# Attention's memory and query projections: one exact fp32 product in place of three split ones

**Profiler page.** How to read it: one execution, slowest core, us unless ns; L and a number is a source line. 1 busy time by engine, 2 the same in 40 slices (tenths; PEclk the granted TensorE clock), 3 DMA queues, 4 the chain that set the end, 5 groups by cost and what they waited for, 6 DMA issues and landing times. The chain is left out here.

```text
span 1265.1 us, 20562 instructions
## 1 busy us (share of the span) xinstructions
PE 1014.5 (80%) x5784; PEld 800.9 (63%) x5784; DVE 927.3 (73%) x1824; ACT 692.9 (55%) x1171; POOL 773.4 (61%) x661
## 2 busy tenths in 40 slices
PE   0068988999880779999999999987658997999981
PEld 0047877999870656555565566643347886999960
DVE  5965775666477169999999999999855666666564
ACT  0234533555562388777767776777233543555562
POOL 3725651554564288979898897989315551554564
PEclk9998997999995989999999999999967998999996
DMA  9282224444252000000000000000073223444266
GB/s 320 66 353 90 96 84 118 136 142 142 85 183 87 3 4 2 4 2 5 4 2 4 2 4 2 2 2 2 1 288 146 80 75 115 145 143 139 93 204 219
DMA packets 78953, 113.67 MB, mean 90 GB/s; under 512 B 17664, under 2 KB 66560, under 8 KB 76928
## 3 DMA queue, kind: packets, MB, share of 16 engines
q1 hardware_dynamic: 63696, 74.05, 18.5%
q0 software_dynamic: 13056, 35.80, 7.9%
q10 hardware_dynamic: 2096, 2.52, 0.6%
HBM read 58.50 MB, written 52.84 MB: 88 GB/s over the span
## 5 line engine op out<-in xcount | busy, mean ns | idle before, releaser
L1712 POOL TENSOR_TENSOR at_feat<-at_feat,at_p 128x1024 f32<-128x1024 f32 x132 | 250.7, 1904 | 55.0 <-DVE at_p L1654 37.2
L1318 PE MATMUL at_psS<-at_feat,at_tri 128*128 128x512 f32 x528 | 249.4, 599 | 12.2 <-DVE at_prod L1567 12.1
L1567 DVE TENSOR_TENSOR at_prod<-at_psS,at_qs 128x1024 f32<-128x1024 f32 x132 | 160.1, 1213 | 16.5 <-PE at_psS L1318 16.3
L1583 DVE TENSOR_REDUCE at_y<-at_prod 128x64 f32<-128x1024 f32 x132 | 159.6, 1209 | 0.2
L1318 PEld LDWEIGHTS at_psS<-at_feat,at_tri 128*128 128x128 f32 x528 | 95.0, 191 | 93.3 <-issue 90.6
L1722 POOL TENSOR_TENSOR at_turns<-at_kvs,theta_turns 128x1024 f32<-128x1024 f32 x66 | 130.3, 1975 | 8.7 <-ACT at_kvs L1471 8.7
L1142 POOL DMA_INDIRECT slots_y<-f1wide,f1index x72 | 69.0, 959 | 92.6 <-ACT f1wide L792 53.9
L1142 POOL DMA_INDIRECT slots_y<-f2wide,f2index x72 | 69.7, 968 | 91.2 <-ACT f2wide L792 53.3
L1440 ACT ACTIVATE at_psA<-at_turns 128x512 f32<-128x512 f32 x132 | 79.0, 599 | 74.5 <-DVE at_turns L1575 74.5
L1340 PE MATMUL at_psW<-wchi,at_xh 128*128 128x288 f32 x264 | 88.2, 334 | 33.0 <-ACT at_qs L1433 30.3
L1134 POOL DMA_INDIRECT slots_x<-f2wide,f2slot x64 | 63.9, 998 | 59.3 <-DVE f2slot L914 26.5
(11 more groups left out here) (413 smaller groups left out, 3009.6 us busy)
## 6 DMA issues: line engine op xcount, KB each, us to landing
f1wide<-slots_x SPq DMA_DIRECT2D x72, 129.0 KB, 2.1
f2wide<-slots_x SPq DMA_DIRECT2D x72, 129.0 KB, 2.1
x_all<-in_x SPq DMA_DIRECT2D x8, 512.0 KB, 12.6
f1y_low<-slots_y SPq DMA_DIRECT2D x16, 256.0 KB, 3.0
f1wide<-slots_y SPq DMA_DIRECT2D x16, 256.0 KB, 3.3
f2y_low<-slots_y SPq DMA_DIRECT2D x16, 256.0 KB, 4.1
f2wide<-slots_y SPq DMA_DIRECT2D x16, 256.0 KB, 5.0
out_x<-x_all SPq DMA_DIRECT2D x8, 512.0 KB, 5.3
```

The costliest lines, as they stand in the source:

```text
L1318: ins = pe.matmul(psS[j % 2][:, i * GN:(i + 1) * GN], tri1[:, :], feat[n % 2][:, j * PCOLS + i * GN:j * PCOLS + (i + 1) * GN], start=True, ...
L1567: v.tensor_tensor(shape(prod[j][:, :]), shape(psS[j % 2][:, :]), q.unsqueeze(2).to_broadcast([P, 2, REP, HM]), ALU.mult).then_inc(prod_don ...
L1583: v.tensor_reduce(y[n % 2][:, j * HM:(j + 1) * HM], prod[j][:, :].rearrange("p (c g m) -> p g c m", c=2, m=M), AX.XY, ALU.add).then_inc(su ...
L1712: g.tensor_tensor(f, f, w, ALU.mult).then_inc(v_ready, 1)
```

**Timings so far.**

| what | before |
|---|---|
| median of 3 runs | 1266.7 us |
| the profiled execution: time, span | 1267.12 us, 1265.1 us |
| TensorE matmul busy | 1014.5 us (80%) |
| VectorE busy | 927.3 us (73%) |
| GpSimd busy | 773.4 us (61%) |
| ScalarE busy | 692.9 us (55%) |
| granted TensorE clock, mean | 0.939 |
| stretch 640 to 680 us (attention): PE, DVE, ACT, POOL busy of 40 us | 36.90, 38.40, 29.67, 32.28 us |
| stretch 30 to 60 us (setup): PE, DVE, ACT, POOL busy of 30 us | 0.00, 28.06, 8.36, 23.86 us |

**Task.**

```python
x = x + 0.5 * ffn(layernorm(x)); x = x + attention(layernorm(x)); x = x + 0.5 * ffn(layernorm(x))

def attention(x, W_in, conv_k, ...):               # x: (1, 4096, 256)
    z = x @ W_in
    z_mem, q_raw = z[..., :288], z[..., 288:]      # 256 keys + 32 weights per row; 512 query columns
    z_mem = causal_conv_per_channel(z_mem, conv_k) # 4 taps
    phi = z_mem[..., :256].reshape(b, l, 32, 8, 1) * theta   # 8 angles per key
    p = exp(clip(scale * z_mem[..., 256:], -20, 20) + log_time_weight)
    den, num_re, num_im = cumsum(p), cumsum(p * cos(phi)), cumsum(p * sin(phi))
    out = combine(num_re / den, num_im / den, q_raw)
    return silu(out) @ W_out
```

**Change tried.** The memory and query weights are kept whole in fp32, with no high and low part, and the rows turned by TensorE are copied out of PSUM once, as fp32. Each product of three float32r matmuls becomes one fp32 matmul. The subtraction that made the low rows in attention (`low_in`, VectorE) goes, as do the copies and subtractions that split the two weight matrices in setup (ScalarE, VectorE, GpSimd), two of four margin buffers' memsets, and one of two margin DMAs per group.

```diff
-        for part in ("hi", "lo"):
-            k["wc" + part] = sb(top, "wc" + part, [P, CB * TAPS * MEM], F32R)
-            k["wq" + part] = sb(top, "wq" + part, [P, CB * 2 * QW], F32R)
+        k["wc"] = sb(top, "wc", [P, CB * TAPS * MEM])
+        k["wq"] = sb(top, "wq", [P, CB * 2 * QW])
...
-                for j in range(TAPS):
-                    act.wait_ge(fold_done, j + 1)
-                    act.activation(by_tap(k["wchi"][:, :])[:, :, j, :], by_block(folded[j % 2][:, :]), ACT.Copy).then_inc(tap_hi, 1)
-                act.wait_ge(q_folded, 1)
-                act.activation(k["wqhi"][:, :], qstage[:, :], ACT.Copy).then_inc(q_hi, 1)
...
-                g.wait_ge(q_hi, 1)
-                g.tensor_tensor(k["wqlo"][:, :], qstage[:, :], k["wqhi"][:, :].bitcast(F32), ALU.subtract).then_inc(lo_done, 1)
...
-                for j in range(TAPS + 1):
+                for j in range(TAPS):
+                    tap = convb[:, j * MEM:(j + 1) * MEM].unsqueeze(1).to_broadcast([P, CB, MEM])
                     ch.wait(step)
-                    if j < TAPS:
-                        tap = convb[:, j * MEM:(j + 1) * MEM].unsqueeze(1).to_broadcast([P, CB, MEM])
-                        if j >= 2:
-                            v.wait_ge(tap_lo, j - 1)
-                        v.tensor_tensor(by_block(folded[j % 2][:, :]), by_block(mem[:, :]), tap, ALU.mult).then_inc(fold_done, 1)
+                    v.tensor_tensor(by_tap(k["wc"][:, :])[:, :, j, :], by_block(mem[:, :]), tap, ALU.mult)
                     step = term()
-                    if j:
-                        v.wait_ge(tap_hi, j)
-                        v.tensor_tensor(by_tap(k["wclo"][:, :])[:, :, j - 1, :], by_block(folded[(j - 1) % 2][:, :]),
-                                        by_tap(k["wchi"][:, :].bitcast(F32))[:, :, j - 1, :], ALU.subtract).then_inc(tap_lo, 1)
...
                     for j in range(TAPS):
                         at = cb * XW + column(m, j)
-                        for xp, wp in ((xh, "hi"), (xl, "hi"), (xh, "lo")):
-                            ins = pe.matmul(psW[:, 0:MEM], xp[g % 2][:, at:at + P],
-                                            k["wc" + wp][:, (cb * TAPS + j) * MEM:(cb * TAPS + j + 1) * MEM],
-                                            start=(i == 0), stop=(i == total - 1))
-                            i += 1
+                        ins = pe.matmul(psW[:, 0:MEM], xT[g % 2][:, at:at + P],
+                                        k["wc"][:, (cb * TAPS + j) * MEM:(cb * TAPS + j + 1) * MEM],
+                                        start=(cb == 0 and j == 0), stop=(cb == CB - 1 and j == TAPS - 1))
...
                     for cb in range(CB):
                         at = cb * XW + column(m, TAPS - 1)
-                        for xp, wp in ((xh, "hi"), (xl, "hi"), (xh, "lo")):
-                            ins = pe.matmul(psW[:, :], xp[g % 2][:, at:at + P], k["wq" + wp][:, cb * 2 * QW:(cb + 1) * 2 * QW],
-                                            start=(i == 0), stop=(i == 5))
-                            i += 1
+                        ins = pe.matmul(psW[:, :], xT[g % 2][:, at:at + P], k["wq"][:, cb * 2 * QW:(cb + 1) * 2 * QW],
+                                        start=(cb == 0), stop=(cb == CB - 1))
...
-                def low_in(n):
...
-                    v.tensor_tensor(block_cols(xl[g % 2])[:, cb, cols], psV[:, :], block_cols(xh[g % 2])[:, cb, cols].bitcast(F32),
-                                    ALU.subtract).then_inc(xl_ready, 1)
...
                     product(n, 2)
-                    low_in(n)
                     fraction(n + 2, 2)
```

More of the change, by code:

```diff
@@ L189, in setup @@
         qre, qim = (sb(c, "raw_q" + n, [P, CB * QW]) for n in ("re", "im"))
-        folded = [sb(c, f"mem_tap{i}", [P, CB * MEM]) for i in range(2)]
         convb = sb(c, "conv_rows", [P, TAPS * MEM])
-        qstage = sb(c, "q_stage", [P, CB * 2 * QW])
+        qstage = k["wq"]
         qtmp = sb(c, "q_tmp", [P, CB * 2 * QW])
@@ L198, in setup @@
         x_in = [sem(f"x_in{g}") for g in range(GROUPS)]
-        hi_done, lo_done, fold_done, tap_hi, tap_lo = (sem(n) for n in ("w_hi_done", "w_lo_done", "fold_done", "tap_hi", "tap_lo"))
-        sp_in, sp_exp, consts, q_folded, q_hi = (sem(n) for n in ("softplus_in", "softplus_exp", "consts", "q_folded", "q_hi"))
+        hi_done, lo_done = sem("w_hi_done"), sem("w_lo_done")
+        sp_in, sp_exp, consts = sem("softplus_in"), sem("softplus_exp"), sem("consts")
         g_chain, v_chain = sem("setup_pool_chain"), sem("setup_dve_chain")
@@ L282, in _ @@
                         q = halves[0][1][2 * cb + i]
-                        last = g.tensor_tensor(q, q, halves[1][1][2 * cb + i], op)
-                last.then_inc(q_folded, 1)
+                        g.tensor_tensor(q, q, halves[1][1][2 * cb + i], op)
                 g.wait_ge(raw_in["wr"], 16)
@@ L1249, in attention @@
         xn = sb(c, "at_xn", [P, GT * D])
-        xh, xl = ring("xh", 2, CB * XW, F32R), ring("xl", 2, CB * XW, F32R)
+        xT = ring("xT", 2, CB * XW)
         kvs = sb(c, "at_kvs", [P, SLOTS * MEM])
@@ L1271, in attention @@
         consts, pads = s("consts"), s("pads")
-        xn_ready, xT_ready, xh_ready, xl_ready, margin_in = s("xn_ready"), s("xT_ready"), s("xh_ready"), s("xl_ready"), s("margin_in")
+        xn_ready, xT_ready, xc_ready, margin_in = s("xn_ready"), s("xT_ready"), s("xc_ready"), s("margin_in")
         mem_ready, kv_ready, q_ready, q_copied = s("mem_ready"), s("kv_ready"), s("q_ready"), s("q_copied")
@@ L1326, in project_memory @@
                     if half == 0:
-                        pe.wait_ge(xh_ready, CB * (g + 1))
-                        pe.wait_ge(xl_ready, CB * (g + 1))
+                        pe.wait_ge(xc_ready, CB * (g + 1))
                         if m == 0:
-                            pe.wait_ge(pads, 4)
+                            pe.wait_ge(pads, 2)
                         if g:
-                            pe.wait_ge(margin_in, 32 * g)
+                            pe.wait_ge(margin_in, 16 * g)
                         need(pe, q_copied, m - 2)
                         need(pe, kv_ready, m)
-                    cb, total = half, CB * TAPS * 3
-                    i = half * (total // 2)
+                    cb = half
                     for j in range(TAPS):
                         at = cb * XW + column(m, j)
-                        for xp, wp in ((xh, "hi"), (xl, "hi"), (xh, "lo")):
-                            ins = pe.matmul(psW[:, 0:MEM], xp[g % 2][:, at:at + P],
-                                            k["wc" + wp][:, (cb * TAPS + j) * MEM:(cb * TAPS + j + 1) * MEM],
-                                            start=(i == 0), stop=(i == total - 1))
-                            i += 1
+                        ins = pe.matmul(psW[:, 0:MEM], xT[g % 2][:, at:at + P],
+                                        k["wc"][:, (cb * TAPS + j) * MEM:(cb * TAPS + j + 1) * MEM],
+                                        start=(cb == 0 and j == 0), stop=(cb == CB - 1 and j == TAPS - 1))
                     if half == 1:
@@ L1352, in project_queries @@
                     need(pe, q_copied, m)
-                    i = 0
                     for cb in range(CB):
                         at = cb * XW + column(m, TAPS - 1)
-                        for xp, wp in ((xh, "hi"), (xl, "hi"), (xh, "lo")):
-                            ins = pe.matmul(psW[:, :], xp[g % 2][:, at:at + P], k["wq" + wp][:, cb * 2 * QW:(cb + 1) * 2 * QW],
-                                            start=(i == 0), stop=(i == 5))
-                            i += 1
+                        ins = pe.matmul(psW[:, :], xT[g % 2][:, at:at + P], k["wq"][:, cb * 2 * QW:(cb + 1) * 2 * QW],
+                                        start=(cb == 0), stop=(cb == CB - 1))
                     ins.then_inc(q_ready, 1)
@@ L1381, in transposes @@
                     if cb:
-                        pe.wait_ge(xl_ready, CB * g + cb)
+                        pe.wait_ge(xc_ready, CB * g + cb)
                     for i in range(GT):
@@ L1393, in turn_out @@
                     if 0 <= g < GROUPS and cb < CB:
-                        pe.wait_ge(xl_ready, CB * g + cb + 1)
+                        pe.wait_ge(xc_ready, CB * g + cb + 1)
                     need(pe, yc_ready, turned[m])
@@ L1481, in normalise_tile, with turn_in @@
                                    bias=k["shift"][:, t:t + 1]).then_inc(xn_ready, 1)
-                def high(n):
+                def turn_in(n):
                     g, cb = (n + 8) // TG, (n + 8) % TG
@@ L1491, in high @@
                         act.wait_ge(q_ready, TG * (g - 1))
-                        act.wait_ge(margin_in, 32 * (g - 1))
-                    act.activation(block_cols(xh[g % 2])[:, cb, MARGIN:MARGIN + GN], psV[:, :], ACT.Copy).then_inc(xh_ready, 1)
+                        act.wait_ge(margin_in, 16 * (g - 1))
```

(14 more changed lines are left out.)

**Outcome.** The kernel now needs 0.71% more time.

| what | before | after |
|---|---|---|
| median of 4 runs | 1267.17 us | 1275.04 us (1274.06 to 1275.75) |
| ratio, 95% interval | | 1.0071 (1.0053 to 1.0089) |
| profiled execution: span | 1265.1 us | 1273.4 us |
| setup, until the first normalised tile of the first feed-forward part | 67.9 us | 62.7 us |
| first feed-forward part | 337.2 us | 338.1 us |

The kernel became slower, by 7.9 us by the medians. In the profiled executions 8.3 us go to -5.2 in setup, +10.2 in attention, and +0.9 and +2.4 in two parts whose code the change does not touch.

A forecast was written before the change was run, and what follows sets the result against it. The prediction took attention to be bound by TensorE and VectorE, both nearly full and holding each other in a ring. Attention +10 us and setup -6 us summed to +4 us: 1271 us, range 1258 to 1284.

The forecast's parts named there:

- the path that paces a tile: Attention: TensorE, ScalarE and VectorE wait on each other in a ring; TensorE time between query copy and later sums lengthens tiles.
- The cost of a pass: Attention's memory projection: exact product 0.48 us against 0.42 for three float32r; two halves add about 0.5 us per tile.
- Tiles that hide part of it: Attention: tiles where VectorE also does the weights' chain hide part of the 14 us from longer projections; no separate size.
- The queries hide: Attention: the query matmuls grow too, but stand before a sum that VectorE reaches late; no price given.
- strongest way to the other side: Attention: projections hide in TensorE's 9.6 us wait for the query copy, VectorE's turn shortens; 1254 us; faster given 0.23.
- The removed subtraction gives back a little: Attention: removing the low part on VectorE gives back a little of the 14 us; no separate size.
- attention's +10 us: Attention in total: 14 us over some 27 steady tiles, less what some tiles hide and the removed low part returns.
- Setup: Setup, ended by VectorE: four subtractions that took 6.2 us go, so it shortens by 6 us.

**Why the prediction was right, and where its sum was not.**

**The outcome.** The forecast was 1271 us, slower; measured were 1275.04 us against 1267.17, slower by 7.9. The main cause, as forecast, is that one exact fp32 product of 288 columns costs TensorE more than the three float32r products that it replaces, on the path that paces a tile. With three float32r products put back in place of every exact one, and all else as changed, the attention part fell from 530.9 to 512.3 us and the kernel to 1252.11 us, 0.9881 of before.

**The cost of a pass: right in kind, too small.** The prediction read passes of 0.24 us for 288 columns out of the 0.43 us between passes of 512, and put half a projection at 1.94 us against 1.68. The trace shows 2.02 and 1.94 us for the two halves after, against 1.69 us for a first half with float32r products; around the second half, 4.52 us pass between the starts of two sums against 4.19. So each half costs 0.33 us more, and a tile has 0.66 us more of TensorE's time and not 0.5. The prediction counted 0.5 us for each of 27 steady tiles, 14 us in all, and the 27 tiles from VectorE's first product on, in which projections still run, were in fact 13.5 us longer with exact products (390.1 us) than with three float32r products put back (376.6). That the two numbers agree is luck: a larger price was paid in full by only part of the tiles.

**Tiles that hide part of it: right in kind, too small.** The prediction took off some of its 14 us because VectorE has more to do in one tile of four. Compared with three float32r products, the exact ones lengthened two tiles in four by 0.7 us (12.81 to 13.56 and 13.74 to 14.42) and the other two, the one in which VectorE has the weights' chain and the one behind it, by 0.24 (16.12 to 16.37 and 13.28 to 13.51). Exact products in the memory projection alone, with float32r in the queries, made the same 27 tiles 390.2 us long. VectorE's wait for the sums, 9.9 us in 160 with exact products against 6.9 with three float32r ones, shows where the cost lands.

**The lead-in: left out.** The prediction priced steady tiles only. From the first normalised tile to VectorE's first product the memory projections of six tiles come first, and this lead-in took 54.6 us with exact products against 49.6 with three float32r ones. Lead-in and tiles together make the 18.6 us.

**The queries hide: right.** The prediction gave the queries no price, since they stand before a sum that VectorE reaches late. Exact products in the queries alone lengthened attention by 1.2 us (1.9 more in the lead-in, 0.8 less at the end), and the 27 tiles by nothing (376.7 us against 376.6). They stand ahead of TensorE's wait for the query copy, which shrank from 9.2 to 5.4 us in 160. The prediction's strongest way to the other side had the memory projection hide in that same wait. It stands behind the wait: with exact products in the memory projection alone the wait shrank only from 9.2 to 7.4 us, and attention grew by 18.0.

**The removed subtraction gives back a little: the mis-sized term.** With the subtraction put back on VectorE, its result read by nobody, attention grew by 6.7 us with float32r products and by 6.3 us with exact ones, of the 10.9 us that VectorE spends on it. Some 4.1 us of this fall in the 27 tiles, where it stands between a product and a fraction that ScalarE waits for, and VectorE had no idle time before it; 2.3 to 2.6 us fall in the lead-in, where the next rows are turned only after it. This and the passes are additive here: the passes cost 18.6 us without it and 18.2 with it. So attention's +10 us, measured as +10.2, came out right by luck, because terms of its sum were off in opposite ways: +18.6 for the passes in place of 14 with a part hidden, and some -6.5 for the subtraction in place of a little. About -1.7 us of attention are left: the run with float32r products and the subtraction took 519.0 us against 520.7 before. Of these, 1.6 us lie in the first of the 27 tiles (14.81 us against 16.42), and the other 26 took 365.9 us against 366.2; what shortened the first was not tried.

**Setup: right.** Setup became shorter by 5.2 us, against 6 forecast. The four subtractions that went took 6.2 us. Part of that came back: the four steps that fold the convolution into the weights took 6.6 us in place of 5.8, and the first split of the feed-forward weights, which now starts while GpSimd still splits others, took 3.8 us where the one of the same size behind it took 2.8. That GpSimd's splits are the cause was not tried.

**What stays open.** The two feed-forward parts, with the same code, add 3.3 us to the profiled execution after. In the eight profiled executions the first took 335.6 to 339.6 us and the second 336.4 to 341.7, the longest of the latter in the changed kernel, without an order that follows the projections. In that part the granted clock was 0.89 after and 0.91 before. Whether the change itself shifts these parts by a few us was not settled; +10.2 and -5.2 explain 5 of the 7.9 us.

**What to carry to other kernels.**

Count a matmul's passes and the distance between their starts, not the instructions: two thirds fewer matmuls in the source were more TensorE time. Where a small operation of one engine stands in the ring that paces a tile, its time can count even if another engine in the same ring is the fuller one (here 6.3 of 10.9 us did), so price both the part that grows and the part that goes by their place in the ring. Here the work ahead of TensorE's wait hid in it, and the work behind it mostly did not. Price the lead-in beside the steady tiles, and look at several tiles in a row: tiles with different work on the other engine paid 0.7 and 0.24 us for the same longer projections.

**What the runs showed of the hardware.**

A float32r product of 288 columns followed the next by 0.13 to 0.14 us and an exact one by 0.48 (1.94 us for four): by columns one pass for the first, and two passes, each nearly twice as long, for the second. The Trainium skill, page TensorE: Matmul & The Clock Gate, section Back-to-back issue gap, gives N / 2.4 + 2.5 ns at the full clock as the gap of a single matmul by itself; by that an estimate for 288 columns is 122 ns. The float32r rows come near it, and the exact ones are four times as far apart.

With one float32r product in place of each exact one TensorE was busy for 81 to 82 of 100 us in attention, and the granted clock there was 0.93 to 0.95 of the full 2.4 GHz, a mean over its two levels, 1.2 and 2.4 GHz. From 645 to 650 us it was 0.66, after 5 us in which TensorE was busy for 2.61. With two or three times the passes, and 93 to 98 us busy, it was 1.00 in the same stretches. The kernel with one product was still the fastest, since VectorE paced it.

In setup before, an operation of VectorE on 128x32 elements that took 0.18 us in seven of nine cases took 2.25 us where it started 0.12 us behind a subtraction of GpSimd of 2.33 us, and ended with it. Where it started at the same time as one of 1.30 us, it took 0.18:

```profile
39.16 1.30 POOL L295 TENSOR_TENSOR f1w2lo<-raw_w,f1w2hi 128x512 fp32r<-128x512 f32 x1
39.16 0.18 DVE L338 TENSOR_SCALAR small<-small 128x32 f32<-128x32 f32 x1
...
55.53 2.33 POOL L298 TENSOR_TENSOR wqlo<-q_stage,wqhi 128x1024 fp32r<-128x1024 f32 x1
55.65 2.25 DVE L338 TENSOR_SCALAR small<-small 128x32 f32<-128x32 f32 x1
```

The Trainium skill, page GPSIMD Engine Reference, section Specifications, says that GpSimd shares its SBUF interfaces with VectorE and contends with VectorE's instructions that run in a 2-port mode or have two SBUF inputs. The second pair of rows shows such a wait; in which mode the operation ran no run shows.
